# Reordering one attention kernel: stack loads before demodulation rows, VectorE's side work in smaller steps, more identity turns

### What does this kernel compute?

```python
x = x * s1[:, None, :]
x = (x - mu) * rsqrt(var + 1e-5)
dc = lambda w, s: rsqrt(einsum('oi,bi->bo', w**2, s**2) + 1e-8)     # demodulation
q = heads((x @ Wq.T) * dc(Wq, s1)); k = heads((x @ Wk.T) * dc(Wk, s1))
v_flat = (x @ Wv.T) * dc(Wv, s1) * s2
out = softmax(q @ k.T / 4) @ heads(v_flat)                          # 16 heads of 16 channels
out = (out @ Ww.T) * dc(Ww, s2) + (v_flat @ Wu.T) * dc(Wu, s2)
result = x_in + quantise(out) @ quantise(ffn_weight).T + bias
```

### What was edited?

It touches the order of work on every engine.

- SyncE issues x's first two parts ahead of the q and k weights (which came from ScalarE's queue). The load of stacks (1, 0) is issued ahead of the demodulation store, the load of (1, 1) behind it.
- ScalarE builds the selection matrices in place of VectorE, and takes the tanh ahead of the first parts.
- VectorE styles the second half of x and adds the bias (8 adds of 2 tiles, at steps 31 to 34 and 106 to 109) in place of GpSimd; norms and sums of the second batch stand at other steps, cut finer.
- TensorE's pieces leave the steps 7, 39 and 71, the ends of chunks; 40 identity turns follow the second weight, 12 more follow the projections, and the query and key norms stand ahead of the stacks.

```diff
-WARM_UP = 28
+WARM_UP = (28, 40, 12)
...
-             (("norm", 0), 4), (("stack", 1, 0), 1), (("stack", 0, 0), 0), (("norm", 1), 5), (("stack", 1, 1), 6), (("stack", 0, 1), 7)]
+             (("norm", 0), 4), (("norm", 1), 5), (("stack", 1, 0), 1), (("stack", 0, 0), 0), (("stack", 1, 1), 6), (("stack", 0, 1), 7)]
...
-                7: ("xT", 1, 0, 0), 8: ("xT", 1, 1, 0), 12: ("qk", 1, 0, 0), 14: ("qk", 1, 0, 1), 17: ("qk", 1, 1, 0), 19: ("qk", 1, 1, 1),
-                21: ("norm", 1), 24: ("xT", 1, 0, 1), 25: ("xT", 1, 1, 1), 27: ("v", 1, 0), 29: ("v", 1, 1),
...
+                8: ("xT", 1, 0, 0), 9: ("xT", 1, 1, 0), 12: ("qk", 1, 0, 0), 14: ("qk", 1, 0, 1), 16: ("qk", 1, 1, 0), 18: ("qk", 1, 1, 1),
+                21: ("norm", 1), 24: ("xT", 1, 0, 1), 25: ("xT", 1, 1, 1), 28: ("v", 1, 0), 33: ("v", 1, 1),
...
+    BIAS_AT = {31 + i: (0, 2 * i) for i in range(4)}
+    BIAS_AT.update({106 + i: (1, 2 * i) for i in range(4)})
...
+            load_stacks(1, 0)
+            learn_path(1)
             sp.wait_ge(demod_done, 4)
             with nc.allow_non_contiguous_dma("four values a partition"):
                 for b in range(B):
                     sp.dma_start(demod_dram[b].rearrange("m c p -> p (m c)"), demod[:, 2, demod_cols(b, (3, 4))]).then_inc(demod_stored, 16)
-            load_stacks(1, 0)
+            load_stacks(1, 1)
             sp.wait_ge(demod_stored, 16 * B)
             sp.dma_start(wu_rows.rearrange("p b m o -> p (b m o)"),
                          demod_dram.rearrange("b m c p -> (b m c p)").rearrange("(o n) -> o n", o=1).partition_broadcast(P)).then_inc(rows_loaded, 16)
-            learn_path(1)
-            load_stacks(1, 1)
...
-            for k in range(KT // 2, KT, 2):
-                nc.gpsimd.tensor_tensor(x0[:, k:k + 2, :], x0[:, k:k + 2, :],
-                                        styles[:, 0, 0:H].unsqueeze(1).to_broadcast([P, 2, H]), ALU.mult).then_inc(x_styled, 1)
...
-                nc.gpsimd.tensor_tensor(x_res[:, b, :, :], x_res[:, b, :, :],
-                                        bias_bc[:].unsqueeze(1).to_broadcast([P, KT, H]), ALU.add).then_inc(x_biased[b], 1)
...
             evacuate_weight(2, wv_T[:])
+            act.wait_ge(ffn_loaded, 64)
+            nc.scalar.activation(delta[:, 1, :], delta[:, 0, :], ACT.Tanh, scale=DELTA_BETA).then_inc(act_step, 1)
             act.wait_ge(demod_done, 1)
...
+            def add_bias(b, k):
+
+                if b == 0:
+                    dve.wait_ge(ffn_loaded, 64)
+                dve.wait_ge(x_again[b], 16)
+                nc.vector.tensor_tensor(x_res[:, b, k:k + 2, :], x_res[:, b, k:k + 2, :],
+                                        bias_bc[:].unsqueeze(1).to_broadcast([P, 2, H]), ALU.add).then_inc(x_biased[b], 1)
...
-            dve.wait_ge(x_styled, 2)
+            dve.wait_ge(x_loaded[2], 16)
+            step(style(0, x0, X_TILES[2]))
...
-            warm_up(ps[:, 0, :], WARM_UP)
+            warm_up(ps[:, 0, :], WARM_UP[0])
             for name, _ in order:
                 early_job(name)
+                if name == ("wT", 1):
+                    warm_up(ps[:, 2, :], WARM_UP[1])
+            wait_evacuated(pe, ("qk", 0, 1))
+            warm_up(ps[:, 2, :], WARM_UP[2])
```

More of the change, by code:

```diff
@@ L103, in adaln_ffn_program @@
     spare_at = {-2: ("v", 0, 0), -1: ("v", 0, 1), 1: ("v", 0, 2), 3: ("v", 0, 3),
[3 rows of a table removed]
[L107 to L111, removed]
[5 rows of a table added]
+                81: ("norm", 3), 83: ("cond", 1, 0), 85: ("cond", 1, 1), 88: ("ffn", 0), 90: ("cond", 2, 0), 92: ("cond", 2, 1),
+                96: ("ffn", 1), 98: ("cond", 3, 0), 101: ("cond", 3, 1), 104: ("ffn", 2), 109: ("ffn", 3),
+                113: ("cond", 4, 0), 115: ("cond", 4, 1), 117: ("cond", 5, 0), 120: ("cond", 5, 1), 122: ("ffn", 4)}
+    BIAS_AT = {31 + i: (0, 2 * i) for i in range(4)}
+    BIAS_AT.update({106 + i: (1, 2 * i) for i in range(4)})
     fills = [name for g, name in sorted(spare_at.items()) if not (name[0] == "cond" and name[2] == 0)]
@@ L213, in adaln_ffn_program @@
         consts_made = sem("consts_made")
-        x_styled = sem("x_styled")
         squares_made = sem("squares_made")
@@ L338, in _, with load_x @@
         def _(sp):
+            def load_x(i):
+                sp.dma_start(x0[:, X_TILES[i], :], x[0].rearrange("(p k) h -> p k h", k=KT)[:, X_TILES[i], :]).then_inc(x_loaded[i], 16)
             sp.dma_start(styles[:, 0, 0:H], cond[0:1, 0:H].partition_broadcast(P)).then_inc(styles_loaded[0], 16)
-            for i, tiles in enumerate(X_TILES):
-                sp.dma_start(x0[:, tiles, :], x[0].rearrange("(p k) h -> p k h", k=KT)[:, tiles, :]).then_inc(x_loaded[i], 16)
+            for i in range(2):
+                load_x(i)
+            for m, w in enumerate((q_weight, k_weight)):
+                sp.dma_start(qk_raw[:, m, :, :], w.rearrange("(c p) i -> p c i", p=P)).then_inc(qk_w_loaded, 16)
+            load_x(2)
             for m, w in enumerate((v_weight, w_weight, u_weight)):
@@ L469, in _ @@
             nc.gpsimd.tensor_copy(ident_bf[:], ident[:]).then_inc(consts_made, 1)
+            nc.gpsimd.memset(select[:].rearrange("p m a n -> p (m a n)").bitcast(F32), 0.0).then_inc(consts_made, 1)
             nc.gpsimd.memset(v_cur[:], 1.0).then_inc(v_room, 1)
@@ L473, in _ @@
             nc.gpsimd.memset(guard_k[0:2, :], 1.0).then_inc(guard_rows, 1)
-            pool.wait_ge(consts_made, 2)
-            pool.wait_ge(styles_loaded[0], 16)
-            pool.wait_ge(x_loaded[2], 16)
-            for k in range(KT // 2, KT, 2):
-                nc.gpsimd.tensor_tensor(x0[:, k:k + 2, :], x0[:, k:k + 2, :],
-                                        styles[:, 0, 0:H].unsqueeze(1).to_broadcast([P, 2, H]), ALU.mult).then_inc(x_styled, 1)
+            pool.wait_ge(consts_made, 3)
             pool.wait_ge(v_room, 1)
@@ L507, in _ @@
             stage_v(1, 0)
-            add_bias(0)
             stage_v(1, 1)
             stage_v(2, 0)
-            add_bias(1)
             stage_v(2, 1)
@@ L522, in _ @@
         def _(act):
-            for m, w in enumerate((q_weight, k_weight)):
-                act.dma_start(qk_raw[:, m, :, :], w.rearrange("(c p) i -> p c i", p=P)).then_inc(qk_w_loaded, 16)
             act.wait_ge(consts_made, 1)
@@ L559, in first_stack @@
                 nc.scalar.activation(stack[:, 0, jp, 0:BANK], bank_of(name), ACT.Copy).then_inc(first_half, 1)
+            act.wait_ge(consts_made, 3)
+            for m, which in enumerate((Q_PART, K_PART)):
+                for part in range(2):
+                    first, second = (i for i in range(SEG) if which[i] == part)
+                    for i in range(P // 32):
+                        rows = slice(i * 32, (i + 1) * 32)
+                        ins = nc.scalar.activation(
+                            select[rows, m, part, :].rearrange("p (d s) -> p d s", s=SEG)[:, :, first:second + 1:second - first],
+                            ident[rows, rows].unsqueeze(2).to_broadcast([32, 32, 2]), ACT.Copy)
+            ins.then_inc(select_made, 1)
             square_styles(0, 0)
@@ L587, in _ @@
                 high_parts(m, 1)
-            act.wait_ge(ffn_loaded, 64)
-            nc.scalar.activation(delta[:, 1, :], delta[:, 0, :], ACT.Tanh, scale=DELTA_BETA).then_inc(act_step, 1)
             for jp in range(JP):
@@ L674, in style, with second_statistics, second_roots @@
                                                styles[:, b, 0:H].unsqueeze(1).to_broadcast([P, tiles.stop - tiles.start, H]), ALU.mult)
-            def norm_second_batch(tiles):
+            def second_statistics(tiles):
                 step(norm_statistics(1, x1, tiles))
                 step(norm_variance(1, tiles))
+            def second_roots(tiles):
                 step(rsqrt(ln, slice(KT + tiles[0], KT + tiles[-1] + 1)))
-                norm_apply(1, x1, tiles)
+            def add_bias(b, k):
[4 more added lines that the diff above has]
+                                        bias_bc[:].unsqueeze(1).to_broadcast([P, 2, H]), ALU.add).then_inc(x_biased[b], 1)
             def square_sums(b, ms, made=None):
@@ L695, in square_sums @@
                             dve.wait_ge(made, m * C + c + 1)
[L697 to L707, removed]
             first_tiles, other_tiles = list(range(KT // 2)), list(range(KT // 2, KT))
@@ L723, in _ @@
             dve.wait_ge(squares_made, 3)
-            square_sums(0, (0, 1), sums_made)
+            square_sums(0, (0,), sums_made)
             dve.wait_ge(var_ready, 2)
@@ L727, in _ @@
             norm_apply(0, x0, other_tiles)
+            square_sums(0, (1,), sums_made)
             rsqrt_by_root(demod, demod_cols(0, (0, 1)), 3).then_inc(demod_done, 1)
@@ L884, in add_residual @@
                 b, k = divmod(2 * u, KT)
-                dve.wait_ge(x_biased[b], 1)
+                dve.wait_ge(x_biased[b], KT // 2)
                 if u >= 2:
@@ L962, in _ @@
                     step(ins)
-                if g == 1:
```

(29 more changed lines are left out.)

### What does the profiler show before the change?

How to read it: one execution, slowest core, us unless ns; L and a number is a source line. 1 busy time by engine, 2 the same in 40 slices (tenths; PEclk the granted TensorE clock), 3 DMA queues, 4 the chain that set the end, 5 groups by cost and what they waited for, 6 DMA issues and landing times.

```text
span 387.8 us, 5408 instructions
## 1 busy us (share of the span) xinstructions
PE 336.5 (87%) x2020; PEld 134.6 (35%) x2020; DVE 200.7 (52%) x509; ACT 258.4 (67%) x292; POOL 35.1 (9%) x38
## 2 busy tenths in 40 slices
PE   6377999997794299899999898999899999999954
PEld 5233533321232023223333332234244433434532
DVE  6954366598942033746192547461736441347384
ACT  1439679783843279668887685697767899777300
POOL 3200000050000000000005020000203110022020
PEclk9688999998989589999999999999899999999988
DMA  6600474000005870008303500071007210000002
GB/s 227 220 1 15 101 180 144 2 0 0 3 0 43 272 176 2 0 3 195 132 2 82 137 0 15 2 191 54 14 12 184 68 41 29 0 15 28 15 0 81
DMA packets 15828, 26.04 MB, mean 67 GB/s; under 512 B 7728, under 2 KB 9648, under 8 KB 15408
## 3 DMA queue, kind: packets, MB, share of 16 engines
q1 hardware_dynamic: 15248, 25.06, 25.1%
q10 hardware_dynamic: 544, 0.52, 0.4%
HBM read 6.96 MB, written 2.10 MB: 23 GB/s over the span
## 4 chain that ended last, share of the span: by engine, by line
PE 68%; DVE 19%; DMA 3%; ACT 3%; SPq 3%; issue 3%; DVEq 0%; ACTq 0%
PE ps L1249 27%; PE ps L1231 17%; PE ps L1026 8%; PE ps L1072 4%; PE ps L1054 3%; PE ps L1076 3%; DVE pv_scaled L859 3%; SPq L318 2%; PE ps L1085 2%; DVE pv_T L849 2%; DMA probs<-in_x_dram 2%; ACT probs L607 1%; DMA k_stack<-parts 1%; PE ps L1062 1%; PE ps L1018 1%
## 5 line engine op out<-in xcount | busy, mean ns | idle before, releaser
L607 ACT ACTIVATE probs<-ps 128x1024 f32<-128x1024 f32 x256 | 240.3, 1045 | 85.6 <-PE ps L1231 85.3
L1249 PE MATMUL ps<-probs,v_cur 128*32 128x512 f32 x1024 | 140.6, 623 | 6.8 <-DVE pv_T L849 6.5
L1231 PE MATMUL ps<-q_stack,k_stack 64*128 64x512 f32 x512 | 97.3, 457 | 14.4 <-DMA k_stack<-parts 12.0
L1231 PEld LDWEIGHTS ps<-q_stack,k_stack 64*128 64x128 f32 x512 | 40.4, 188 | 126.4 <-ACT probs L607 83.7
L1249 PEld LDWEIGHTS ps<-probs,v_cur 128*32 128x32 f32 x1024 | 20.6, 109 | 57.3 <-issue 37.2
L849 DVE STREAM_TRANSPOSE pv_T<-ps 128x512 f32<-128x512 f32 x16 | 11.4, 714 | 55.6 <-PE ps L1249 55.6
L1026 PE MATMUL ps<-xn_T,wqk_T 128*128 128x512 f32 x64 | 34.4, 668 | 6.0 <-DVE parts L733 3.1
L859 DVE TENSOR_TENSOR pv_scaled<-pv_T,pv_inverse 32x256 f32<-32x256 f32 x64 | 33.2, 519 | 1.2
L795 DVE TENSOR_REDUCE small<-ps 128x16 f32<-128x512 f32 x8 | 5.5, 684 | 38.8 <-PE ps L1076 38.8
L486 POOL COPY v_cur<-v_sb 128x512 f32<-128x512 f32 x6 | 3.7, 611 | 227.6 <-PE ps L1249 160.3
L902 DVE TENSOR_SCALAR parts<-ps,demod 128x512 fp32r<-128x512 f32 x12 | 9.0, 751 | 26.8 <-PE ps L1026 26.8
(11 more groups left out here) (125 smaller groups left out, 226.3 us busy)
## 6 DMA issues: line engine op xcount, KB each, us to landing
q_stack<-parts SPq DMA_DIRECT2D x56, 128.0 KB, 2.9
k_stack<-parts SPq DMA_DIRECT2D x56, 128.0 KB, 2.9
x_res<-in_x_dram SPq DMA_DIRECT2D x3, 1024.0 KB, 5.3
out_dram<-late SPq DMA_DIRECT2D x8, 256.0 KB, 2.6
probs<-in_x_dram SPq DMA_DIRECT2D x2, 256.0 KB, 6.8
probs<-in_x_dram SPq DMA_DIRECT2D x1, 512.0 KB, 8.1
k_stack<-parts SPq DMA_DIRECT2D x8, 64.0 KB, 2.1
q_stack<-parts SPq DMA_DIRECT2D x8, 64.0 KB, 2.1
```

The lines of the kernel that those rows point to most:

```text
L607: nc.scalar.activation(probs[:, at:at + 2 * BANK], ps[:, bank:bank + 2, :].rearrange("p a n -> p (a n)"), ACT.Exp, scale=SCALE).then_inc(e ...
L1231: ins = nc.tensor.matmul(ps[:, 2 * (i % S_BUFS) + tile, :], k_stack[rows, a, h, kt * P:(kt + 1) * P], q_stack[rows, a, h, qh * BANK:(qh + ...
L1249: ins = nc.tensor.matmul(ps[j * HEAD_W:(j + 1) * HEAD_W, PV_BANK, :], v_cur[:, a, kt, j, :], probs[:, at:at + BANK], start=(kt == 0), stop ...
```

### How fast was the old version?

| What | Value |
|---|---|
| Time of the profiled execution | 389.58 us |
| Its span in the trace | 387.8 us |
| TensorE (PE) busy | 336.5 us, 87% |
| ScalarE (ACT) busy | 258.4 us, 67% |
| VectorE (DVE) busy | 200.7 us, 52% |
| GpSimd (POOL) busy | 35.1 us, 9% |
| Mean granted TensorE clock | 0.943 |
| Chain that ended last | PE 68%, DVE 19%, DMA 3%, ACT 3%, SyncE's queue 3% |
| PE busy in 80 to 100 us | 16.86 of 20 us |
| PE busy in 100 to 110 us | 6.93 of 10 us |
| PE busy in 120 to 130 us | 1.12 of 10 us |
| Granted TensorE clock in 130 to 140 us | 0.56 |
| Four scalings (L859) of the chunk from 104.19 us | 1.71 us |
| Eight projections (L1026) from 27.29 us, in the chain | 3.69 us |
| PE busy in 180 to 260 us | 75.67 of 80 us |
| PE busy in 370 to 387.8 us | 7.68 of 17.8 us |

### Faster or slower?

Change in run time: -7.5%.

The changed kernel takes 360.01 us (median of 4 runs, 359.85 to 360.66) against 389.83 us (387.39 to 390.07) for the kernel before, timed beside it: 0.925 of the time, 95% interval 0.921 to 0.929, 29.8 us less.

The account below looks back on a forecast made before the run. TensorE was taken to bound the attention loop, with gains where it stands idle: 12 + 2 (stacks) + 6 (VectorE late) + 3 (start) + 1 (pieces) = 24 us, so 366 us, range 360 to 373; faster 0.97.

Parts of the forecast that it names:

- stacks ahead of the store: Before step 30: second pair's first stacks issued ahead of the demodulation store, minus 12 us waits and about 2 us slow matmuls.
- VectorE no longer late: From 78 to 110 us: bias on VectorE in pieces and norms spread out, 6 of some 9 us idle and slow time back.
- start: At the kernel's start: identity turns keep the clock up and the tanh's table load leaves the path, net minus 3 us.
- pieces against chunk ends: In the attention loop: pieces that fill TensorE's time during the transposes at chunk starts, minus 1 us.
- The prediction's way to the slower side: Other half's stacks land 12 us late, VectorE's bias steps and 52 turns add 4 us: 394 us; slower given 0.02.
- the 40 turns: At the first eight projections: keep the clock up, save 2.5 us of TensorE's time, part of it hidden by VectorE's coefficients.
- the table load: At the start: the tanh with its 1.28 us table load leaves the path.
- the 12 turns: The last identity turns, behind the projections: may cost 0.5 us.
- the styling on VectorE: At the start: styling half of x on VectorE may cost about 1 us.

### Why the time came out 6 us below the prediction, inside its range

The prediction was 366 us in a range of 360 to 373; the changed kernel took 360.01 us, which is inside by 0.01 us, and that is luck. The mechanisms that it named were at work, but two of its terms were too small. Below, the attention loop has 128 steps, eight to a chunk; stretches by chunk run from one of VectorE's transposes of a chunk's result to the next. A piece is a bit of other matmul work that fills one step.

**The main cause.** The order of SyncE's queue held the second pair's stacks back. In the kernel before, the load of the first half's stacks stood behind a store that waits for VectorE's last demodulation step (118.5 us), although VectorE had written the last of its data by 94.3 us; TensorE waited 9.1 and 2.9 us, and ran at the lower clock around it (0.76 granted on average in that chunk, 1.00 after the change). With the load issued first, and the two weight transposes that need the demodulation rows moved from steps 35 and 37 to 54 and 46, and nothing else changed, the kernel before fell from 389.1 to 375.1 us: 14 of the 29.8 us, the largest part. With the queue's old order put back in the changed kernel the time rose from 360.0 to 379.1 us.

The sum of the prediction against what the runs and the two traces show (profiled executions, 29.0 us in all):

| Term | Predicted | Measured | How |
|---|---|---|---|
| stacks ahead of the store | 14 | 13.9 | stacks and w, u alone: chunks 3 and 4 less 15.2 us, chunks 5 to 15 more 1.3 |
| VectorE no longer late | 6 | 8.6 | chunk 2 less 6.7; chunks 3 and 4 another 3.1; chunk 1 more 1.2 (wait of 1.1 us for VectorE to empty a turned x) |
| start | 3 | 3.0 | 3.6, of which 0.66 us is a transpose that moved to chunk 1 |
| pieces against chunk ends | 1 | 4.4 | 3.1, and 1.3 for the two transposes that moved there |
| tail | 0 | -0.9 | 24.95 against 24.01 us, by the clock (last section) |

**Stacks: right in mechanism and size.** The prediction gave 12 us for the waits and 2 us for slow matmuls behind them. It did not name what the edit needs beside it: without moving the w and u transposes, 3.5 us came back as a wait of TensorE for VectorE, which waited for the rows that now stood behind the other stacks (378.9 us measured with the queue's order changed alone). The prediction's way to the slower side was that the other half's stacks land late, with eight steps of room, for 394 us. It did not come true: no wait for a DMA is left in the loop. The room is sixteen steps and not eight: the last issue of those stacks ends at 122.3 us and TensorE reads them at 145.7 us. Nor do its terms give 394: 12 and 4 us on top of 366 are 382 us, and 394 needs all the other gains to be lost as well.

**VectorE late: right in mechanism, too small.** The prediction expected 6 of some 9 us back. Of the measured 8.6 us, 5.0 can be put down to the bias by its price in the changed kernel: put back on GpSimd there, its first add, 4.57 us long, stretched the four scalings from 1.70 to 5.86 us, TensorE waited 3.29 us and then spent 1.67 us more at the lower clock; the time rose from 360.0 to 365.3 us. In the kernel before, a single scaling took 4.46 us and ended at 84.56 us, 0.3 us after GpSimd's add, while the next three took 0.42 us each: VectorE did not slow down, it stood still. The view of the four scalings (duration in ns, min/median/max; first and last start in us):

```profile
L859 DVE TENSOR_TENSOR pv_scaled<-pv_T,pv_inverse x4: 412/416/4464, 80.1 to 85.4; 32x256 f32<-32x256 f32 x4
```

The Trainium skill, "SBUF — State Buffer", section "Who interferes with whom", states that a VectorE instruction with two SBUF inputs contends with a GpSimd instruction that reads SBUF, and calls the port pair that they share an exclusive lock; the trace agrees with its 4.46 against 0.42 us. The other 3.6 us are put down to the finer steps: before, layer norm, its roots and the check of the norms stood ahead of the chunk's transpose, which started 1.9 us after its matmuls had ended (103.18 against 101.3 us); in the changed kernel it started 0.2 us after them. No run isolated these 3.6 us; they are read from the traces.

**Start: 3 us came out in this pair of executions, in part by luck.** The prediction's own parts do not give its 3 us: 2.5 for the 40 turns and 1.28 for the table load, less 0.5 for the 12 turns and 1 for the styling on VectorE, are 2.3 us at most. And the measured 3.0 us hangs on the execution: with the same code in start and chunk 0, this stretch took from 55.31 to 57.68 us, which makes the term 3.0 to 5.3 us. The 40 turns did keep the first eight projections at the full clock (3.67 against 6.16 us), but that was hidden, as the prediction said of part of it: without the 40 and the 12 turns the second eight started at the same 23.6 us. That kernel took 361.1 us against 360.0, a difference within the intervals; executions in which the second eight took the same 5.37 us put all the turns at 1.4 us (57.0 to 57.1 against 58.4 us up to the end of chunk 0). By the traces this came behind the projections, where the 12 turns stand, for which the prediction expected a cost of 0.5 us.

Two more things were missed at the start. x's first part is styled from 5.56 us and not 7.79 us, and the prediction had no term for these 2.2 us. Its load, now issued ahead of the weights', lands in 4.4 us and not 6.8 (the page's median of both parts). By the trace this needed a second edit: before, VectorE built the selection matrices until 7.19 us and then waited only 0.59 us for x, so an earlier load alone could have given 0.6 us; ScalarE builds them now. Neither was tested by itself. And TensorE then waited 3.57 us for ScalarE, and the second eight projections ran for the most part at the lower clock (6.35 against 3.67 us). The table load left its old place but not the path quite: it ended at 21.1 us, while the coefficients were done at 20.3 us, so the first parts waited 0.9 us for it.

**Pieces against chunk ends: the mis-sized term.** The prediction gave 1 us; it is 4.4 us. It counted only pieces that fill TensorE's time during a transpose. It left out the other side: a quantisation keeps VectorE busy for 4.5 us (270.16 to 274.66 us in the kernel before), and where its piece stood at step 86 VectorE reached the chunk's transpose late, 1.91 us of wait with slow matmuls behind it:

```profile
275.34 1.94 PE L1249 MATMUL ps<-probs,v_cur 128*32 128x512 f32 x8 [1.91 <-DVE pv_T L849]
```

With the late pieces back at their old steps the chunks 5 to 15 took 207.75 us against 203.67, with waits of 1.20 and 1.91 us at steps 71 and 87. The piece at the chunk's end (step 71) is worth 0.95 us of these 4.1 us, near what the prediction gave for its kind; the other 3.1 us lie in chunks 10 to 15, where the quantisation stands.

### What carries over to other kernels?

A queue that issues in program order should be sorted by when each transfer's data are ready and when its reader needs it; look for a wait of the bottleneck engine for a DMA whose source was written long before, and then for the next reader behind it in the same queue, for the wait may move there (14.9 us gained in one chunk, 3.8 given back in the next, until the readers moved too). Work given to GpSimd because it is idle is not free while VectorE has two-input operations to do on the critical path: 5 us for one 4.6 us add, where the same adds in small steps on VectorE cost nothing that shows. Where a bottleneck engine waits, count the slow matmuls behind the wait as well: here they added a quarter (3.2 us on 13.2 in chunk 3) to a half (1.67 on 3.29 behind the bias) to the price.

### What did the runs show of the hardware?

**The clock after one and the same gap.** Four of the kernels (the changed one and those with the old queue order, the bias on GpSimd and the late pieces at their old steps) run the same code up to the second eight projections, with the same idle time of 3.56 or 3.57 us ahead of them. The timelines of the first, third and fourth:

```profile
23.61 6.35 PE L1039 MATMUL ps<-xn_T,wqk_T 128*128 128x512 f32 x8 [3.57 <-ACT xn_T L536]
```

```profile
24.05 5.37 PE L1046 MATMUL ps<-xn_T,wqk_T 128*128 128x512 f32 x8 [3.56 <-ACT xn_T L545]
```

```profile
23.90 3.67 PE L1039 MATMUL ps<-xn_T,wqk_T 128*128 128x512 f32 x8 [3.56 <-ACT xn_T L536]
```

The granted clock from 23.5 to 30 us was 0.58, 0.74 and 1.00: the same gap was followed by most, some or none of the eight projections at 1.2 GHz and not 2.4. The one with the old queue order had 5.37 us again. Any difference of up to 2.7 us in the start is thus no evidence for an edit; the stretches behind it, which agree to 0.04 us from kernel to kernel where the code is the same, are what to compare. Chunk 2 of the kernel before is the exception. There, with the same code and the same wait of 3.14 or 3.15 us, four projections took 2.69 us in the kernel before, 2.81 with the w and u transposes moved and 3.78 with the stacks first alone, and the chunk 24.12, 24.24 and 25.21 us:

```profile
89.86 3.78 PE L1026 MATMUL ps<-xn_T,wqk_T 128*128 128x512 f32 x4 [3.15 <-DVE parts L733]
```

The Trainium skill, "TensorE: Matmul & The Clock Gate", section "What's actually happening", calls the number of slow matmuls at a kernel's start run-variable, as what the clock goes by does not start anew with the kernel. The traces agree: the same 28 identity turns at the start took from 4.59 to 6.18 us, and the rows above show the like behind waits inside the kernel.

**The tail** varies in the same way, and not by any edit. Behind the last chunk's transpose the kernel before took 24.01 us and the changed one 24.95, with TensorE busy for 13.89 and 15.28 us at a granted clock of 0.86 and 0.75. But the kernel before with the stacks first alone also took 24.92 us there (378.6 less 353.68), and the changed kernel with its late pieces at their old steps 24.04 us (359.6 less 335.56), with the tail's code unchanged in both.
